# New instruction prices in the planner that orders each engine's threads

### What is the reference?

```python
x = x + 0.5 * ffn(layernorm(x))     # silu(g) * u, 512 -> 1408 -> 512, ternary weights with scales
x = x + mamba(layernorm(x))
x = x + 0.5 * ffn(layernorm(x))     # the same weights
# mamba, I = 1024 channels, N = 16 states, per sequence of 1024 steps:
h, gate = split(x @ W_in.T)
h = silu(causal_conv4(h) + conv_b)
ts, B, C = rms-normed parts of h @ Wx.T
delta = softplus(ts @ Wdt.T + dt_bias)
s[t] = exp(delta[t] * A) * s[t-1] + delta[t] * B[t] * h[t]     # 1024 x 16 states
y[t] = sum_n s[t] * C[t] + D * h[t];  out = (y * silu(gate)) @ Wout.T
```

### Which lines change?

The durations in `Sketch` get new constants. Fixed costs of ACT and DVE fall, that of POOL rises while its cost per column falls; ACT pays 0.092 us for each operand that is a column of scales or biases; narrow matmuls (under 256 columns) cost 0.16 us, 512 columns stay at 0.239 us; `bn_aggr` is priced at 36 columns. `PEF` is no longer used, and `MARGIN`, `SPARE`, `LATE`, `ISSUE`, `LAND` and `DWELL` are untouched. No instruction of any thread changes; the change acts through `Plan.order` alone.

```diff
--- before.py
+++ after.py
@@ -116,15 +116,16 @@
 
     def took(self, n, more=0.0):
         if self.eng == "act":
-            self.time += 0.17 + n / 1200.0 + more
+            self.time += 0.09 + n / 1190.0 + more
         elif self.eng == "dve":
-            self.time += 0.09 + n / 960.0 + more
+            self.time += 0.05 + n / 962.0 + more
         else:
-            self.time += 0.08 + n / 455.0 + more
+            self.time += 0.16 + n / 474.0 + more
         return self
 
     def matmul(self, out, a, b, is_transpose=False, **k):
-        self.time += PEF * (0.107 if is_transpose else max(width(out) / 2400.0, 0.107))
+        n = width(out)
+        self.time += 0.115 if is_transpose else 0.16 if n < 256 else n / 2140.0
         return self
 
     def activation(self, out, a, f, bias=None, scale=None, **k):
@@ -132,7 +133,8 @@
             self.table = "ln"
         elif f in (ACT.Tanh, ACT.Exp):
             self.table = "tanh"
-        return self.took(width(out), 0.1 if f == ACT.Identity and scale is not None else 0.0)
+        columns = sum(x is not None and not isinstance(x, float) for x in (bias, scale))
+        return self.took(width(out), 0.092 * columns)
 
     def tensor_scalar(self, out, *a, **k):
         return self.took(width(out))
@@ -147,7 +149,7 @@
         return self.took(width(a))
 
     def bn_aggr(self, out, a):
-        return self.took(16)
+        return self.took(36)
 
     def tensor_reduce(self, out, a, *k):
         return self.took(width(a))
@@ -155,11 +157,11 @@
     def tensor_tensor(self, out, a, b, op):
         return self.took(80 * width(out) if op == ALU.pow else width(out))
 
-    def scalar_tensor_tensor(self, out, *a, **k):
-        return self.took(width(out), 0.06)
+    def scalar_tensor_tensor(self, out, a, scalar, *rest, **k):
+        return self.took(width(out), 0.0 if isinstance(scalar, float) else 0.063)
 
     def tensor_tensor_scan(self, out, a, b, init, *k):
-        return self.took(2 * width(out), 0.0 if init == 0.0 else 0.06)
+        return self.took(2 * width(out), 0.0 if isinstance(init, float) else 0.06)
 
     def dma_start(self, out, a):
         size = 4
```

### Where does the old version spend its time?

One profiled execution on the slowest core, in us unless ns is written; L12 is line 12 of the kernel. 1 busy time (PEld: TensorE's weight loads), 2 busy tenths in 40 slices (PEclk: granted clock), 3 DMA queues, 4 the chain that ended last, 5 costly groups with the idle time before them and its releaser, 6 DMA issues. The chain is left out here.

```text
span 2944.6 us, 38165 instructions
## 1 busy us (share of the span) xinstructions
PE 2434.3 (83%) x12266; PEld 1988.3 (68%) x12266; DVE 2496.5 (85%) x3131; ACT 1754.9 (60%) x2995; POOL 2260.7 (77%) x1370
## 2 busy tenths in 40 slices
PE   6677778788877898879978899888988796589968
PEld 5566667567666776667756787667776685478757
DVE  5549898788998998899977898899987898899973
ACT  5446567576656666655755557576666566565532
POOL 2238868887986889869996689978798688979852
PEclk9768989888989999989988799898998897699979
DMA  7634562673578367855687356874567555756634
GB/s 272 234 121 146 180 238 98 211 246 130 193 257 297 115 202 242 315 192 161 198 281 270 124 176 215 289 287 135 177 234 284 205 188 206 253 180 203 214 133 141
DMA packets 293951, 606.65 MB, mean 206 GB/s; under 512 B 23024, under 2 KB 23792, under 8 KB 293744
## 3 DMA queue, kind: packets, MB, share of 16 engines
q1 hardware_dynamic: 293744, 604.13, 59.8%
HBM read 451.47 MB, written 152.57 MB: 205 GB/s over the span
## 5 line engine op out<-in xcount | busy, mean ns | idle before, releaser
L1886 POOL TENSOR_TENSOR sbuf<-dus,bring 128x1024 f32<-128x1024 f32 x512 | 1221.9, 2402 | 252.0 <-PE pt L1363 134.1
L1513 ACT ACTIVATE pa<-dls,cst 128x512 f32<-128x512 f32 x1024 | 691.0, 688 | 456.9 <-DVE sbuf L1687 438.1
L1363 PE MATMUL pt<-ident,sbuf 128*128 128x128 f32 x4096 | 663.0, 300 | 244.7 <-DVE sbuf L1687 114.7
L1363 PEld LDWEIGHTS pt<-ident,sbuf 128*128 128x128 f32 x4096 | 527.9, 154 | 389.1 <-DVE sbuf L1687 155.6
L1283 PE MATMUL pm<-xT,wring 128*128 128x512 f32 x2816 | 711.7, 401 | 18.3 <-ACT spx L1427 8.8
L1687 DVE TENSOR_TENSOR_SCAN sbuf<-pa,carry,sbuf 128x512 f32<-128x512 f32 x512 | 635.3, 1267 | 67.5 <-POOL sbuf L1886 44.7
L1687 DVE TENSOR_TENSOR_SCAN sbuf<-pa,sbuf 128x512 f32<-128x512 f32 x512 | 608.7, 1210 | 64.7 <-ACT pa L1513 60.4
L1295 PE MATMUL pm<-wring,act 128*128 128x512 f32 x2176 | 585.9, 413 | 50.8 <-DVE hd L1615 22.6
L1283 PEld LDWEIGHTS pm<-xT,wring 128*128 128x128 f32 x2816 | 518.7, 190 | 121.8 <-issue 20.6
L1698 DVE SCALAR_TENSOR_TENSOR acc<-pt,cT,acc 128x512 f32<-128x512 f32 x768 | 547.6, 737 | 61.3 <-PE pt L1363 57.7
L1295 PEld LDWEIGHTS pm<-wring,act 128*128 128x128 f32 x2176 | 406.2, 195 | 143.9 <-issue 27.3
(11 more groups left out here) (137 smaller groups left out, 2274.6 us busy)
## 6 DMA issues: line engine op xcount, KB each, us to landing
wring<-wsp SPq DMA_DIRECT2D x408, 512.0 KB, 4.3
bring<-b_d SPq DMA_DIRECT2D x256, 256.0 KB, 3.8
xn_d<-tb SPq DMA_DIRECT2D x24, 1024.0 KB, 9.7
xnb<-xn_d SPq DMA_DIRECT2D x19, 1024.0 KB, 7.3
x_d<-tb SPq DMA_DIRECT2D x16, 1024.0 KB, 5.8
u_d<-hd SPq DMA_DIRECT2D x64, 256.0 KB, 4.1
sg_d<-hd SPq DMA_DIRECT2D x64, 256.0 KB, 3.9
tb<-x_d SPq DMA_DIRECT2D x16, 1024.0 KB, 7.3
```

The lines of the kernel that those rows point to most:

```text
L1363: ins = e.matmul(pt[u.pt[tt]][:, k * P:(k + 1) * P], sbuf[:, u.s3, k, tt * P:(tt + 1) * P], ident[:, :], is_transpose=True, start=True, st ...
L1513: e.activation(pa[k % 2][:, :], dls[:, k, :], ACT.Exp, scale=col(C_A + (4 * u.ig + k) * N + u.n)).then_inc(S.a_exp, 1)
L1886: e.tensor_tensor(sbuf[:, u.s3, h * m:(h + 1) * m, :], dus[:, h * m:(h + 1) * m, :], bring[:, u.s2:u.s2 + 1, :].broadcast_to([P, m, TC]), ...
```

### How fast was the old version?

| | |
|---|---|
| time, median of 3 runs (lowest, highest) | 2955.68 us (2943.15, 2956.81) |
| the profiled execution | 2946.41 us, span 2944.6 us |
| instructions | 38165 |
| PE busy | 2434.3 us (83%) |
| DVE busy | 2496.5 us (85%) |
| POOL busy | 2260.7 us (77%) |
| ACT busy | 1754.9 us (60%) |
| mean granted clock of TensorE | 0.894 of full speed |

### Did it help?

The kernel needs nearly the same time, 0.45% less.

The changed kernel took 2936.56 us (median of 12 runs, 2932.12 to 2940.5), the kernel before, on the same chips, 2954.58 us (2941.44 to 2962.59). The ratio is 0.9955 with a 95% interval of 0.994 to 0.997: faster by 0.45%, which is clear of zero and just inside half a per cent (the two medians alone stand at 2936.56 / 2954.58 = 0.9939). The profiled executions lie closer together than the medians: that of before was in the faster half of its runs (2946.41 us), that of the changed kernel was its second slowest (2940.23 us). Their spans are 2944.6 and 2938.3 us, 6.3 us apart. The two traces therefore show only about a third of the difference of the medians, and small differences between waits are read with care. The forecast gave its largest chance, 0.42, to a gain of over half a per cent; what came had 0.31.

What follows compares the result with a forecast made beforehand. The prediction took the kernel to be bound by the recurrence across engines, with no engine full. Closing about a sixth of DVE's mean-to-best gap, 2 us in 400, gives 15 us of 2956, so 2940 us; range 2905 to 2985.

Steps and rivals of the forecast that it cites:

- What bounds the kernel: Whole kernel: bound by the recurrence, POOL, ACT, DVE and PE waiting for each other in a loop, no single engine full.
- only idle time can move: All engines: no instruction is added, dropped or resized, so only idle time between instructions can change.
- the new prices are nearer to the chip: Planner's prices: nearer to the trace, as for 512-column DVE operations 0.66 us apart, old price 0.683, new 0.645.
- the forecast's 1 to 13%: Planner's prices: the corrections are 1 to 13%, most of DVE's and POOL's under 7%.
- the order changes by one or two positions: Greedy plan's order: it changes in many places, by one or two positions.
- the truer order makes the gain: DVE's 400 us stretches: closing about a sixth from mean (some 354 us busy) to best (366) wins 2 us, 15 of 2956.
- The waits named as the place of the gain: Misplaced instructions lengthen POOL's 134.1 us and DVE's 57.7 for transposes, ACT's 438.1 for scans; most of ACT's costs nothing.
- The way to the other side: DVE and ACT results planned 0.04 to 0.08 us early, in-order engines stall: about 2980 us; slower by over 0.5%, chance 0.27.

### Why the prediction came out as it did

**The main cause.** The kernel does the same work in another order, and the order won 0.45% (ratio 0.9955, 0.994 to 0.997). A gain of this size needs no truer price: of four steps of 2 ns that leave the prices as wrong as they were, two gave it too. The planner takes the instruction that can start first, so a small touch of a price gives another interleaving. With all old prices kept and one DVE price moved by 2 ns, from 0.09 to 0.088 us, the kernel stood at 0.9949; with one ACT price moved from 0.17 to 0.168 us, at 0.9946. Neither removes the errors of up to 0.08 us that the change removes, and both gained as much. The opposite 2 ns steps of the same two prices gave 0.999 each, with intervals that include 1. The order before was thus among the slower draws of its neighbourhood: none of its four neighbours was slower. That a redraw suffices for the gain is shown; that the truth of the prices had no part in it is not.

**What bounds the kernel, and that only idle time can move: right as far as the runs show it.** DVE was busy for 2496.5 us before and 2493.0 after, POOL for 2260.7 and 2259.8. With every price moved from the old value as far as the change moves it, but to the other side, so that the errors are about doubled, the kernel took 3056.75 us (1.0325), and DVE's idle time, span less busy, rose from 448.1 to 544.6 us while its busy time rose by 15.6.

**That the new prices are nearer to the chip: right in the main.** DVE operations with 512 columns and a column operand followed each other at 0.66 us in the trace (0.683 old, 0.645 new, so the error only shrinks from 0.023 to 0.015), a plain ACT copy at 0.52 (0.597 old, 0.520 new). POOL's product of 1024 columns, the costliest group, stood at 2.35 us, and its price went the wrong way, from 2.331 to 2.320. The corrections are also larger than the forecast's 1 to 13%: a matmul of under 256 columns goes from 0.120 to 0.16 us, a third dearer.

**That the order changes by one or two positions: mis-sized.** Half of DVE's instructions moved by 12 places or more, and up to 56. Moves of the forecast size are what the 2 ns steps gave: in the median none to 2 places, though up to 54.

**That the truer order makes the gain, about 15 us, by closing a sixth of the distance between a mean and the best stretch of DVE: the step that is not borne out, though its size came out.** The mean of DVE's busy time over the five stretches of 400 us between 300 and 2300 us went from 353.8 to 352.7 us, not up by 2 us as the step had it. With the stretch to 2600 us taken in, DVE's work rose by 1.65 us in 2300, where the step needs about 11.5; the two traces are only 6.3 us apart, so this is weak evidence by itself. The kernels with only a part of the new prices speak against the step too: DVE's alone gave 0.9947 and ACT's alone 0.9892 (0.9851 to 0.9932), though ACT is the engine with the most slack, and the whole gave less than ACT's alone and no more than DVE's. The medians fell by 18.0 us, the ratio is worth 13, and 15.7 was forecast (2955.68 to 2940). That is a number that came out by luck as far as the runs show: redraws with no truer price gave anything from 0.1 to 0.54%.

**The waits named as the place of the gain.** POOL's wait for the transposes did fall, from 134.1 to 121.4 us. DVE's wait for them rose, from 57.7 to 69.5, and ACT's for the scans rose from 438.1 to 486.3, which ACT's slack takes. The wait that followed the prices was another one, DVE's scan waiting for the exponential: 83.0 to 98.1 us in the kernel before and its four neighbours 2 ns away, 66.8 and 71.8 with the new prices of DVE or of ACT alone, 47.2 to 61.8 in the changed kernel and its two neighbours 2 ns away, 124.3 with errors doubled. So the new prices did change the plan in a systematic way. In the changed kernel most of that gain was given back at once. The scan needs the exponential and POOL's product, and its wait for the product went from 48.3 to 66.5 us as the other fell from 83.0 to 57.6: together 131.3 and 124.1 us. The kernel with old prices and the one ACT price at 0.168 us has 87.4 + 36.7 = 124.1 us too. Nor does this sum order the kernels: it was 105.4 us in the fastest (the changed kernel with its DVE price at 0.052 us, 2919.86 us) and 106.6 with DVE's new prices alone, at 2938.94 us.

**The way to the other side, margins too thin for the cheaper prices, did not come.** No kernel with new prices was slower than the one before; 2980 us was forecast for that case, and the slowest median of the three was 2936.56.

**How much the truth of the prices is worth stays open.** It counts when errors are large: doubled, they cost 3.25%. Near the chip's own distances no slope is resolved. The changed kernel and its two neighbours have a mean ratio of 0.9938, and the four kernels with one old price moved by 2 ns one of 0.9969 (0.9975 with the kernel before itself, at 1, among them), while the kernels within one group differ by up to 0.54%. The groups overlap (0.9955 in one, 0.9946 and 0.9949 in the other). But all five kernels with new prices, in whole or in part, lie at 0.9955 or under it, and three of the five with old prices lie at 0.999 or over it. A lasting advantage of 0.3 to 0.4%, most of the change's own gain, is therefore possible, and more orders on each side would be needed to tell. Which places of the sequence make one order 0.5% faster than its neighbour was not isolated.

**The granted clock is a second open end.** In single runs of the kernel before, time and TensorE's granted clock go together: of 50 runs, the seven at 0.902 or 0.903 of full speed took 2935.9 to 2947.8 us (median 2942.6), the eight at 0.893 or less 2948.3 to 2969.4 (median 2953.8). The changed kernel's twelve runs were at 0.904 to 0.908, and its six at 0.904 and 0.905 have a median of 2939.7 us. So a part of its gain may go with the clock, and which of the two causes the other is not shown. A better clock is not needed for a gain of this size: with the one ACT price at 0.168 us the clock was 0.895 to 0.898 at 2935.1 us, with ACT's new prices alone 0.895 to 0.901 at 2925.7.

The Trainium skill, page "PSUM — Partial Sum Buffer", section "Engine vs sequencer instructions", says that the queues of ScalarE, VectorE and GpSimd are strictly first in, first out. No run here tests the order within a queue. What the runs show is that order alone moves the waits: with the same work, POOL's wait for the transposes went from 134.1 us to 204.7 with errors doubled.

### What carries over to other kernels?

Where a greedy planner sets the order, one new time says little about the change that caused it: touch a price by a meaningless 2 ns a few times on both sides, measure the spread (up to 0.54% here), and credit the change only with what stands clear of it. Do the same around the changed kernel, for a small real advantage shows only in the means of several orders. Correct prices in earnest where they are off by much, since twice these errors cost 3.25%; past that, trying several nearby orders and keeping the fastest gave more here (0.991 was 2 ns away from the changed kernel). When a wait shrinks, add up all the waits of the instruction behind it: with two inputs, the other one can take most of the gain.

### What did the runs show of the hardware that was not expected?

Three things:

- The time of the same work moved by 0.45 to 0.54% for 2 ns in a number that the chip never sees, and the asymmetry was large: correcting the errors gave 0.45%, doubling them took 3.25%.
- The granted clock of TensorE went with the prices from kernel to kernel, and with the time within one kernel (above). In the profiled executions it was 0.894 before and 0.895, 0.895, 0.895 and 0.898 in the four neighbours 2 ns away, and 0.904 to 0.906 in the changed kernel and its two neighbours; yet 0.904 came with a median of 2933.73 us and 0.895 with 2935.1. Single runs overlap: the kernel before reached 0.903, and the changed kernel with its ACT price at 0.088 us fell to 0.900. In the stretch from 1500 to 1900 us the clock rose from 0.87 to 0.93, and TensorE did 1738 matmuls in place of 1675 in the same busy time (338.71 and 338.98 us). With errors doubled the clock was 0.876. TensorE waits for the scans in this kernel and POOL waits for TensorE's transposes, so whether a better clock wins time by itself was not isolated.
- The longest single wait of the scan for POOL's product was 16.4 us before and 16.3 after the change, but only 3.3 us with errors doubled and 7.2 in the changed kernel with its DVE price at 0.052 us: the length of the worst stall said nothing of the whole time.
